# Softmax attention: the causal mask is added by VectorE in the row maximum, and masked scores are kept in SBUF

## The chip, the cores and the metric

One core of a Trainium2 chip runs the whole program. Its engines are TensorE (PE in the profile), VectorE (DVE), ScalarE (ACT), GpSimd (POOL) and SyncE (SP), which here issues the DMAs. The metric is the device time of one execution in microseconds (us), as the median of several runs.

## The reference

`x` is (8, 256, 512), the context as well, all in fp32. Four layers follow one another, each on the layer-normalised `x` and added back to it: linear attention, a ternary feed-forward layer, softmax attention, and a second ternary feed-forward layer. The change lies in the softmax attention. It has 16 query heads of 128 columns in 4 groups, and each group of 4 heads shares one key head and one value head:

```python
q, k = rms_norm(q, q_norm_w), rms_norm(k, k_norm_w)      # k_ctx too
q = q * cos + rotate_half(q) * sin                       # k too, k_ctx not
k_full = concatenate([k_ctx, k], axis=1)                 # 256 + 256 keys
causal = where(j > i, -inf, 0.0)
mask = concatenate([zeros((L, T)), causal], axis=1)      # context keys are never masked
scores = einsum('blhd,bmhd->bhlm', q, k_full) * scale + mask
out = einsum('bhlm,bmhd->blhd', softmax(scores), v_full)
return out.reshape(B, L, H * D) @ wo
```

## The kernel before

The four layers run one after another as phases with the prefixes a, b, c and d on their tensors; `softmax_attention_phase` is c. Nothing of one phase overlaps with the next. Order within a phase is written out by hand: each engine has its own program, its instructions run in that order, and semaphores join the engines.

Phase c runs over 4 head groups (g), and in each over 8 batch rows (b): 32 turns, numbered n. A turn does the attention of one batch row for the 4 heads of a group, and in between prepares keys, values and queries of turn n + 1. Products are made of pairs: each fp32 operand is held as a high part `_hi` and the rest `_lo`, and `pair_matmul` issues three products (hi hi, hi lo, lo hi). ScalarE copies the high part out of PSUM, then VectorE writes the difference (`lo_of`).

The 256 query rows are two tiles (tt) of 128. Tile 0 sees 384 keys (256 of the context and its own 128), tile 1 sees 512. A unit u = 0 to 3 is a tile and a pair of heads: u = 0, 1 are tile 0, u = 2, 3 are tile 1. Each unit has one PSUM area of 1024 columns (two banks, one for each head): `s_area` is pA, pB, pC, pD for u = 0, 1, 2, 3. The same areas serve later in the turn: pA for keys and values of the next turn and for the attention output, pB and pC for transposed probabilities, transposed queries and the output projection, pD for the queries and transposed keys of the next turn.

The way of a unit through the engines:

- TensorE, `scores`: for each of two heads three products of 384 or 512 columns. Before the third, a 128 x 128 product of the identity with `causal_r` (0, and -1e30 above the diagonal) adds the mask to the last 128 columns (L1255). Then `full["s"]`.
- VectorE, `row_max`: one TENSOR_REDUCE over both heads (L1628), then `n_bias` = -max * q_scale (L1633).
- ScalarE, `exps`: for each head, exp(q_scale * s + n_bias) from the PSUM area into `probs` in SBUF, with the row's sum (L1415); then `done["s"]`. It first waits until the previous turn's transposes have read `probs` (`full["pT"]`).
- VectorE, `invert` and `normalise`: 1 / sum, and `probs` times it (L1638, L1644).
- TensorE, `probs_T`: 128 x 128 transposes into pB or pC (L1265). ScalarE `probsT_hi` (L1424), VectorE `probsT_lo` (L1593). Then `values`, `oT_hi`, `oT_lo` and `project`.

TensorE's order in a turn is: scores 0 to 3; wait for `done["s"]` of u=0; keys and values of the next turn (pA); wait for `done["s"]` of u=1; `probs_T(0)`; wait for u=2; `probs_T(1)`; wait for u=3; query(0); wait for `probsT_lo(0)`, since `probs_T(2)` writes pB again; `probs_T(2)`; query(1); wait for `probsT_lo(1)`; `probs_T(3)`; values of both tiles; transposes of next keys and queries among the two projections.

VectorE's order is: `row_max(0)`, `row_max(1)`, invert and normalise 0, `row_max(2)`, invert and normalise 1, `row_max(3)`, `kv_squares(0)` (sums of squares `k_ss`, L1600, and `v_lo`, L1602), invert and normalise 2, rotation of the keys, invert and normalise 3, `kv_squares(1)`, key rows, `probsT_lo(0)`, more key rows, `probsT_lo(1)` to `(3)`, the differences of the output, keys and queries, and the two residual additions `y` (L1669). In the first turn of groups 1 to 3 (pos "start") `weight_lo("wo")` stands ahead of `probsT_lo(0)`. Before the first turn, ScalarE copies `ident` and `causal` to `ident_r` and `causal_r` (semaphore `tables`).

The functions that the diff touches:

Of the kernel before, what the change touches and what calls it, by code (L numbers as in the profile page):

```python
# [1073 lines left out]
def softmax_attention_phase(nc, d, stack, src, dst):  # L1074
# [18 lines left out]
    half, q_eps, k_eps = consts[:, 0:HG], consts[:, HG:2 * HG], consts[:, 2 * HG:2 * HG + 2]  # L1093
    ident, causal = t.sb("ident", [P, P]), t.sb("causal", [P, P])
    ident_r, causal_r = t.sb("ident_r", [P, P], F32R), t.sb("causal_r", [P, P], F32R)
    q_raw = t.sb("q_raw", [P, TB, HG * HD1])
    sq = t.sb("sq", [P, TB, HG * HD1])
    sq_k = t.sb("sq_k", [P, TB, HD1])
# [31 lines left out]
    loaded = t.sems("loaded", "const xn ctx res wq wkv wo")  # L1130
    init_done, tables, rope_w = t.sem("init_done"), t.sem("tables"), t.sem("rope_w")

# [28 lines left out]
    with nc.Block() as block:  # L1161
        @block.sync
        def _(sp):
# [17 lines left out]
            load_wq(0)  # L1181
            for name, dst_c in (("ident", ident), ("causal", causal), ("cos", cos), ("sin", sin)):
                sp.dma_start(dst_c[...], d[name]).then_inc(loaded["const"], 16)
# [36 lines left out]
        def _(pe):  # L1220
# [25 lines left out]
            def scores(u, n):  # L1246
                tt, pr = divmod(u, 2)
                kb = keys_of(tt)
                for j in range(2):
                    h = 2 * pr + j  # L1250
                    out = s_area[u][:, j * 512:j * 512 + kb * P]
                    for k, (x, z) in enumerate(((0, 0), (0, 1), (1, 0))):
                        if k == 2:

                            pe.matmul(out[:, (kb - 1) * P:kb * P], ident_r[:, :], causal_r[:, :], start=False, stop=False)  # L1255
                        mm = pe.matmul(out, qT[x][:, h, tt * P:tt * P + P], keysT[z][:, 0:kb, :].rearrange("p k c -> p (k c)"),
                                       start=(k == 0), stop=(k == 2))
                mm.then_inc(full["s"], 1)
# [30 lines left out]
            pe.wait_ge(loaded["const"], 16 * 10)  # L1289
            pe.wait_ge(tables, 2)  # L1290
            keys_T(0)
# [3 lines left out]
            def turn(g, b, n, pos, odd):  # L1295
# [11 lines left out]
                scores(3, n)  # L1307
                pe.wait_ge(done["s"], 4 * n + 1)
                if front:
# [41 lines left out]
        def _(act):  # L1351
# [26 lines left out]
            def square_q(m, tt):  # L1378
# [195 lines left out]
        def _(dve):  # L1574
# [49 lines left out]

            def row_max(u, n):
# [58 lines left out]
            qT_lo(1, 0)  # L1684
            weight_lo("wo", 4)

            def turn(g, b, n, pos, odd):
                first, front, prep = pos == "first", pos != "last", pos not in ("pen", "last")
                row_max(0, n)
                row_max(1, n)  # L1690
                invert(0, n)
                normalise(0, n)
                row_max(2, n)
                invert(1, n)
                normalise(1, n)
                row_max(3, n)
                if front:
# [115 lines left out]
```

## Time and profile before

| what | value |
|---|---|
| runs | 1873.45 us median of 3 (1872.12 to 1877.05) |
| profiled execution | 1877.31 us, its span 1875.3 us |
| busy over the span | PE 1711.7 us (91%), PEld 1384.4 (74%), DVE 1234.4 (66%), ACT 1040.3 (55%), POOL 843.6 (45%) |
| phase c | about 560 to 1605 us of the span |

"Busy" is time in which an engine has an instruction under way; PEld is TensorE's loading of weights. Matmuls are pipelined: a row's length runs from its issue to its modelled end, and the next one starts well before that end. What a matmul costs TensorE is therefore read from start to start. In a timeline each line is: start and length in us, engine, line of the kernel, operation, output<-inputs (partitions x elements, type); in brackets the idle time just ahead, and who ended it.

### The profile page before, as it was taken

To read this page: it belongs to the slowest core of one execution; us is meant where nothing else is said; L and a number is where in the kernel's file an instruction comes from. 1 tells how busy PE (TensorE), PEld (TensorE's weight loads), DVE (VectorE), ACT (ScalarE), POOL (GpSimd) and SP (SyncE) were. 2 spreads that over 40 slices of the span, in tenths; PEclk is the share of its full clock that TensorE was granted. 3 is DMA by queue.
4 is the path that set the end of the run, shared out by engine and by line. 5 is a ranking of instruction groups with operands and counts; after the bars stand their busy time and mean duration, and the time that the engine had idled before them with its cause. 6 is when DMAs were issued, how large, how long until landed. Compare 5 with 4: busy or idle time off the path is not lost. (4 is left out here: it accounts for less than half of the span.)

```text
span 1875.3 us, 30066 instructions
## 1 busy us (share of the span) xinstructions
PE 1711.7 (91%) x10212; PEld 1384.4 (74%) x10244; DVE 1234.4 (66%) x2293; ACT 1040.3 (55%) x2096; POOL 843.6 (45%) x869
## 2 busy tenths in 40 slices
PE   7999999599958999999999999999999999568897
PEld 7999998355537888888888888888888888424443
DVE  4334664399846766667666766766767576469995
ACT  5655444266736655646556565555656555246664
POOL 1111110155437363554636445363644535047876
PEclk9999998799988999999999999999999999889999
DMA  8744675423243222123221232212121220341221
GB/s 306 287 167 167 240 292 213 150 90 106 89 171 125 68 62 73 45 76 128 67 68 46 89 107 76 69 59 76 46 79 57 68 67 23 109 156 51 67 67 40
DMA packets 94211, 203.56 MB, mean 109 GB/s; under 512 B 8352, under 2 KB 42272, under 8 KB 89760
## 3 DMA queue, kind: packets, MB, share of 16 engines
q1 hardware_dynamic: 94112, 202.28, 30.5%
q8 instruction: 57, 0.93, 0.2%
q14 instruction: 42, 0.34, 0.1%
HBM read 157.30 MB, written 44.96 MB: 108 GB/s over the span
## 5 line engine op out<-in xcount | busy, mean ns | idle before, releaser
L1532 POOL TENSOR_TENSOR c_k_sse<-c_k_ss,c_consts 128x2 f32<-128x2 f32 x64 | 12.6, 197 | 464.7 <-DVE c_k_ss L1600 464.6
L1415 ACT ACTIVATE c_probs<-c_A,c_n_bias,c_q_scale 128x384 f32<-128x384 f32 x64 | 42.5, 667 | 153.6 <-DVE c_n_bias L1633 153.6
L1593 DVE TENSOR_TENSOR c_probsT_lo<-c_C,c_probsT_hi 128x768 fp32r<-128x768 f32 x64 | 69.7, 1089 | 74.6 <-ACT c_probsT_hi L1424 74.6
L1644 DVE TENSOR_SCALAR c_probs<-c_probs,c_p_inv 128x384 f32<-128x384 f32 (+1 forms) x256 | 104.6, 451 | 4.6
L63 PE MATMUL c_D<-c_wq_hi,c_xnT_hi 128*128 128x512 f32 x256 | 105.2, 411 | 0.0
L63 PE MATMUL c_A<-c_probsT_hi,c_v_hi 128*128 128x512 f32 x224 | 93.9, 419 | 11.3 <-DVE c_probsT_lo L1593 11.3
L63 PE MATMUL c_D<-c_wq_hi,c_xnT_lo 128*128 128x512 f32 x256 | 100.3, 392 | 0.0
L63 PE MATMUL c_D<-c_wq_lo,c_xnT_hi 128*128 128x512 f32 x256 | 100.0, 391 | 0.0
L1593 DVE TENSOR_TENSOR c_probsT_lo<-c_B,c_probsT_hi 128x768 fp32r<-128x768 f32 x64 | 69.7, 1089 | 37.1 <-ACT c_probsT_hi L1424 37.1
L1593 DVE TENSOR_TENSOR c_oT_lo<-c_A,c_oT_hi 128x512 fp32r<-128x512 f32 x64 | 43.9, 690 | 72.5 <-ACT c_oT_hi L1429 72.5
L63 PE MATMUL c_A<-c_probsT_hi,c_v_lo 128*128 128x512 f32 x224 | 88.8, 397 | 0.0
L63 PE MATMUL c_A<-c_probsT_lo,c_v_hi 128*128 128x512 f32 x224 | 88.7, 396 | 0.0
L1520 POOL TENSOR_TENSOR c_q_rows<-c_q_a,c_q_b 128x512 f32<-128x512 f32 x64 | 85.0, 1328 | 6.9 <-POOL c_q_b L1516 3.8
L1514 POOL TENSOR_TENSOR c_q_a<-c_q_raw,c_q_cos 128x512 f32<-128x512 f32 x64 | 86.3, 1349 | 2.0 <-ACT c_q_raw L1376 1.9
L63 PE MATMUL c_A<-c_wkv_hi,c_xnT_hi 128*128 128x256 f32 x256 | 73.1, 286 | 15.1 <-DVE c_wkv_lo L1579 14.7
L930 POOL TENSOR_TENSOR d_h<-d_gate,d_up 128x1024 f32<-128x1024 f32 x32 | 75.6, 2361 | 23.8 <-DVE d_up L1001 23.3
L1502 POOL TENSOR_TENSOR c_ctxT_lo<-c_raw_ctx,c_ctxT_hi 128x1024 fp32r<-128x1024 f32 x32 | 77.1, 2410 | 14.7 <-ACT c_ctxT_hi L1369 14.7
L827 PE MATMUL d_ps<-d_w_down,d_hqT 128*128 128x512 bf16 x241 | 57.2, 391 | 22.2 <-ACT d_hqT L877 20.5
L1386 ACT ACTIVATE c_sq<-c_q_raw 128x128 f32<-128x128 f32 x256 | 76.2, 303 | 0.0
L943 POOL TENSOR_TENSOR d_hq<-d_h,d_consts 128x1024 bf16<-128x1024 f32 x32 | 60.0, 1896 | 29.2 <-ACT d_h L891 29.2
L63 PE MATMUL c_A<-c_wkv_hi,c_xnT_lo 128*128 128x256 f32 x256 | 72.8, 285 | 0.0
L63 PE MATMUL c_A<-c_wkv_lo,c_xnT_hi 128*128 128x256 f32 x256 | 72.8, 284 | 0.0
(311 smaller groups left out, 6054.2 us busy)
## 6 DMA issues: line engine op xcount, KB each, us to landing
a_ffn_raw<-in_ffn_w SPq DMA_DIRECT2D x8, 3072.0 KB, 17.1
a_ffn_raw<-in_ffn_w SPq DMA_DIRECT2D x8, 2496.0 KB, 10.3
c_raw_xn<-xnT SPq DMA_DIRECT2D x64, 256.0 KB, 3.3
c_raw_ctx<-in_ctxT SPq DMA_DIRECT2D x32, 512.0 KB, 4.9
c_x_res<-xw SPq DMA_DIRECT2D x32, 512.0 KB, 3.7
xw<-c_y SPq DMA_DIRECT2D x32, 512.0 KB, 2.8
ffn_ternary<-a_ffn_out SPq DMA_DIRECT2D x4, 1536.0 KB, 15.2
ffn_ternary<-a_ffn_out SPq DMA_DIRECT2D x4, 1248.0 KB, 8.8
```

Of the source, the lines that this page charges most:

```text
L63: mm = pe.matmul(out, a, b, start=(k == 0), stop=(k == n - 1))
L827: mm = pe.matmul(y_ps, hqT[:, c, :], w_down[:, c, :], start=(c == 0), stop=(c == HC - 1))
L930: pool.tensor_tensor(hid(h, half_no), hid(gate, half_no), hid(up, half_no), ALU.mult).then_inc(hs["prod"], 1)
L943: pool.tensor_tensor(hid(hq, half_no), hid(h, half_no), magic.unsqueeze(2).broadcast_to([P, 2, Q4]), ALU.subtract).then_inc(hs["hq"], 1)
L1386: ins = act.activation(sq[:, tt, cols], q_raw[:, tt, cols], ACT.Square, scale=float(HD1) ** -0.5, accum_out=q_ss[:, tt, h:h + 1])
L1415: ins = act.activation(probs[:, u, j, 0:kb * P], s_area[u][:, j * 512:j * 512 + kb * P], ACT.Exp, bias=n_bias[:, u, j:j + 1], scale=q_scal ...
L1502: pool.tensor_tensor(flat(ctxT[1]), flat(raw_ctx), f32(flat(ctxT[0])), ALU.subtract).then_inc(done["ctx"], 1)
L1514: pool.tensor_tensor(q_a[:, :, :], rows, cos_w, ALU.mult)
L1520: pool.tensor_tensor(q_rows[:, tt, :], q_a[:, :, :].rearrange("p a b -> p (a b)"), q_b[:, :, :].rearrange("p a b -> p (a b)"), ALU.add).th ...
L1532: pool.tensor_tensor(k_sse[:, i, :], k_ss[:, i, :], k_eps, ALU.add).then_inc(lk["ssek"], 1)
L1593: dve.tensor_tensor(dst_pair[1], ps_ap, f32(dst_pair[0]), ALU.subtract).then_inc(out_sem, 1)
L1644: ins = dve.tensor_scalar(row, row, p_inv[:, u, j:j + 1], None, ALU.mult)
```

## The change

- The product with `causal_r` is gone from `scores`. `ident_r`, `causal_r` and the semaphore `tables` go with it.
- A table `mask` of 128 x 512 is in SBUF: zeros (GpSimd memset) and the causal block in its last 128 columns (DMA). A unit of kb key blocks takes its last kb * 128 columns.
- `row_max` is, for each unit, a two-column memset of `carrier` and, for each head, one `tensor_tensor_reduce`: it writes scores + mask to `probs` in SBUF and their maximum to `s_max`. VectorE now does the wait for the previous turn's transposes.
- `exps` reads `probs` and writes it in place.
- TensorE's waits for the exponentials (`done["s"]`) become waits for the maxima (`lk["max"]`), since nothing reads the area after the maximum.
- The squares of the queries (`sq`) have one buffer in place of two, and wait for those before.

```diff
@@ scores (TensorE)
-                        if k == 2:
-                            pe.matmul(out[:, (kb - 1) * P:kb * P], ident_r[:, :], causal_r[:, :], start=False, stop=False)
@@ turn (TensorE)
-                pe.wait_ge(done["s"], 4 * n + 1)
+                pe.wait_ge(lk["max"], 4 * n + 1)
...
-                pe.wait_ge(done["s"], 4 * n + 4)
+                pe.wait_ge(lk["max"], 4 * n + 4)
@@ square_q (ScalarE)
+                if not (isinstance(m, int) and m == 0) or tt:
+                    act.wait_ge(lk["ssq"], k - 1)
...
-                    ins = act.activation(sq[:, tt, cols], q_raw[:, tt, cols], ACT.Square, scale=float(HD1) ** -0.5,
+                    ins = act.activation(sq[:, cols], q_raw[:, tt, cols], ACT.Square, scale=float(HD1) ** -0.5,
@@ exps (ScalarE)
-                if not first:
-                    act.wait_ge(full["pT"], 4 * (n - 1) + u + 1)
...
-                    ins = act.activation(probs[:, u, j, 0:kb * P], s_area[u][:, j * 512:j * 512 + kb * P], ACT.Exp,
+                    ins = act.activation(probs[:, u, j, 0:kb * P], probs[:, u, j, 0:kb * P], ACT.Exp,
@@ before the first turn (ScalarE)
-            act.copy(ident_r[:, :], ident[:, :]).then_inc(tables, 1)
-            act.copy(causal_r[:, :], causal[:, :]).then_inc(tables, 1)
@@ before the first turn (GpSimd)
+            pool.memset(mask[:, 0:(KB - 1) * P], 0.0)
@@ row_max (VectorE)
+                if not first:
+                    dve.wait_ge(full["pT"], 4 * (n - 1) + u + 1)
                 dve.wait_ge(full["s"], 4 * n + u + 1)
-                dve.tensor_reduce(s_max[:, u, :], s_area[u][:, :].rearrange("p (j c) -> p j c", j=2)[:, :, 0:kb * P], AX.X, ALU.max)\
-                   .then_inc(lk["max"], 1)
+                dve.memset(carrier[:, :], 0.0)
+                for j in range(2):
+                    ins = dve.tensor_tensor_reduce(out=probs[:, u, j, 0:kb * P], in0=s_area[u][:, j * 512:j * 512 + kb * P],
+                                                   in1=mask[:, (KB - kb) * P:KB * P], scale=1.0, scalar=-3.0e38,
+                                                   op0=ALU.add, op1=ALU.max, accum_out=s_max[:, u, j:j + 1])
+                ins.then_inc(lk["max"], 1)
```

## Rows read from the trace of the kernel before

**Rows 1.** Stretch: start:end, length, busy PE PEld DVE ACT POOL, PEclk, DMA.
```profile
560.00:1595.00 1035.00, 1005.83 (x5879) 876.27 (x5878) 697.33 (x1388) 604.23 (x1553) 532.07 (x577) 0.99 0.22 72
```

**Rows 2.** Timeline, TensorE scores, one inner turn: start, length in us.
```profile
908.02 0.34 PE L1256 MATMUL c_A<-c_keysT_hi,c_qT_hi 128*128 128x384 f32 x1
908.20 0.34 PE L1256 MATMUL c_A<-c_keysT_lo,c_qT_hi 128*128 128x384 f32 x1
908.38 0.22 PE L1255 MATMUL c_A<-c_causal_r,c_ident_r 128*128 128x128 f32 x1
...
908.66 0.33 PE L1256 MATMUL c_A<-c_keysT_hi,c_qT_hi 128*128 128x384 f32 x1
...
910.57 0.40 PE L1256 MATMUL c_C<-c_keysT_hi,c_qT_hi 128*128 128x512 f32 x1
910.80 0.40 PE L1256 MATMUL c_C<-c_keysT_lo,c_qT_hi 128*128 128x512 f32 x1
...
911.38 0.39 PE L1256 MATMUL c_C<-c_keysT_hi,c_qT_hi 128*128 128x512 f32 x1
```

**Rows 3.** Timeline, TensorE, same turn: transposes u=2, second value product.
```profile
923.61 1.04 PE L1265 MATMUL c_B<-c_ident,c_probs 128*128 128x128 f32 x8
...
930.71 0.47 PE L63 MATMUL c_A<-c_probsT_hi,c_v_hi 128*128 128x512 f32 x1 [0.37 <-DVE c_probsT_lo L1593]
```

**Rows 4.** Timeline, VectorE, same stretch; idle before, its releaser, in brackets.
```profile
902.54 0.68 DVE L1593 TENSOR_TENSOR c_keysT_lo<-c_D,c_keysT_hi 128x512 fp32r<-128x512 f32 x1
903.13 0.68 DVE L1593 TENSOR_TENSOR c_qT_lo<-c_B,c_qT_hi 128x512 fp32r<-128x512 f32 x1
...
909.49 0.96 DVE L1628 TENSOR_REDUCE c_s_max<-c_A 128x2 f32<-128x768 f32 x1 [0.58 <-PE c_A L1256]
...
912.33 0.17 DVE L1638 RECIPROCAL c_p_inv<-c_p_sum 128x2 f32<-128x2 f32 x1 [0.41 <-ACT c_probs L1415]
...
917.36 0.42 DVE L1600 TENSOR_REDUCE c_k_ss<-c_sq_k 128x2 f32<-128x256 f32 x1 [0.47 <-ACT c_sq_k L1396]
...
922.25 0.95 DVE L1593 TENSOR_TENSOR c_probsT_lo<-c_B,c_probsT_hi 128x768 fp32r<-128x768 f32 x1
...
929.34 1.23 DVE L1593 TENSOR_TENSOR c_probsT_lo<-c_C,c_probsT_hi 128x1024 fp32r<-128x1024 f32 x1 [2.39 <-ACT c_probsT_hi L1424]
```

**Rows 5.** VectorE groups by shape: busy us, mean ns of one, idle before.
```profile
L1628 DVE TENSOR_REDUCE c_s_max<-c_C 128x2 f32<-128x1024 f32 x32 | 39.0, 1219 | 0.0
...
L1628 DVE TENSOR_REDUCE c_s_max<-c_A 128x2 f32<-128x768 f32 x32 | 30.7, 958 | 20.0 <-PE c_A L1256 17.5 <-PE c_B L1256 2.5
...
L1602 DVE TENSOR_TENSOR c_v_lo<-c_A,c_v_hi 128x256 fp32r<-128x256 f32 x64 | 26.6, 416 | 0.0
L1669 DVE TENSOR_TENSOR c_y<-c_C,c_x_res 128x512 f32<-128x512 f32 x32 | 22.1, 692 | 46.6 <-PE c_C L63 46.6
...
L1633 DVE SCALAR_TENSOR_TENSOR c_n_bias<-c_s_max,c_q_scale 128x2 f32<-128x2 f32 x128 | 20.7, 162 | 6.7
...
L1061 DVE SCALAR_TENSOR_TENSOR b_y<-b_ps,b_h_dq,b_x_res 128x512 f32<-128x512 f32 x16 | 12.0, 750 | 9.0 <-PE b_ps L827 7.1 <-issue 1.8
```

**Rows 6.** Timeline, VectorE, first FFN stage: a memset between two instructions.
```profile
395.85 0.69 DVE L954 BATCH_NORM_STATS2 b_stats<-b_x_ln 128x6 f32<-128x512 f32 x1
396.57 0.18 DVE L957 BATCH_NORM_AGGREGATE b_moments<-b_stats 128x2 f32<-128x6 f32 x1
```

**Rows 7.** ScalarE groups, 1024-column copies: from SBUF, and from PSUM.
```profile
L1369 ACT CAST c_ctxT_hi<-c_raw_ctx 128x1024 fp32r<-128x1024 f32 x32 | 34.0, 1062 | 0.0
...
L1424 ACT CAST c_probsT_hi<-c_B 128x1024 fp32r<-128x1024 f32 x32 | 32.6, 1018 | 14.8 <-PE c_B L1265 14.8
```

**Rows 8.** Waits: waiter <- waited for: total us, times, longest us.
```profile
ACT c_sq_k L1396 <- PE c_A L63: 41.1, 59, 0.9
```

**Rows 9.** Timeline, TensorE, transposes u=2 in a group's first turn.
```profile
858.61 1.09 PE L1265 MATMUL c_B<-c_ident,c_probs 128*128 128x128 f32 x8 [1.76 <-DVE c_probsT_lo L1593]
```

**Rows 10.** Timeline, TensorE, before the first turn: transposed queries.
```profile
572.20 1.12 PE L1243 MATMUL c_C<-c_ident,c_q_rows 128*128 128x128 f32 x4 [3.83 <-POOL c_q_rows L1520]
```

More of the change, by code:

```diff
@@ L1093, in softmax_attention_phase @@
     half, q_eps, k_eps = consts[:, 0:HG], consts[:, HG:2 * HG], consts[:, 2 * HG:2 * HG + 2]
-    ident, causal = t.sb("ident", [P, P]), t.sb("causal", [P, P])
-    ident_r, causal_r = t.sb("ident_r", [P, P], F32R), t.sb("causal_r", [P, P], F32R)
+    ident = t.sb("ident", [P, P])
+    mask = t.sb("mask", [P, KB * P])
+    carrier = t.sb("carrier", [P, 2])
     q_raw = t.sb("q_raw", [P, TB, HG * HD1])
-    sq = t.sb("sq", [P, TB, HG * HD1])
+    sq = t.sb("sq", [P, HG * HD1])
     sq_k = t.sb("sq_k", [P, TB, HD1])
@@ L1130, in softmax_attention_phase @@
     loaded = t.sems("loaded", "const xn ctx res wq wkv wo")
-    init_done, tables, rope_w = t.sem("init_done"), t.sem("tables"), t.sem("rope_w")
+    init_done, rope_w = t.sem("init_done"), t.sem("rope_w")
     lk = t.sems("lk", "ssq sseq scq qb sqk ssk ssek rk ka krot max bias pinv p")
@@ L1181, in _ @@
             load_wq(0)
-            for name, dst_c in (("ident", ident), ("causal", causal), ("cos", cos), ("sin", sin)):
+            for name, dst_c in (("ident", ident), ("causal", mask[:, (KB - 1) * P:KB * P]), ("cos", cos), ("sin", sin)):
                 sp.dma_start(dst_c[...], d[name]).then_inc(loaded["const"], 16)
@@ L1289, in _ @@
             pe.wait_ge(loaded["const"], 16 * 10)
-            pe.wait_ge(tables, 2)
             keys_T(0)
@@ L1317, in turn @@
                     keys_values(kv_ps[1], ctxT, wkv_ctx, "kv_ctx")
-                pe.wait_ge(done["s"], 4 * n + 2)
+                pe.wait_ge(lk["max"], 4 * n + 2)
                 probs_T(0, n)
-                pe.wait_ge(done["s"], 4 * n + 3)
+                pe.wait_ge(lk["max"], 4 * n + 3)
                 probs_T(1, n)
-                pe.wait_ge(done["s"], 4 * n + 4)
+                pe.wait_ge(lk["max"], 4 * n + 4)
                 if front:
@@ L1623, in ctx_rows, with row_max @@
                 ins.then_inc(done["kv_ctx"], 1)
-            def row_max(u, n):
+            def row_max(u, n, first):
                 kb = keys_of(u // 2)
+                if not first:
+                    dve.wait_ge(full["pT"], 4 * (n - 1) + u + 1)
                 dve.wait_ge(full["s"], 4 * n + u + 1)
-                dve.tensor_reduce(s_max[:, u, :], s_area[u][:, :].rearrange("p (j c) -> p j c", j=2)[:, :, 0:kb * P], AX.X, ALU.max)\
-                   .then_inc(lk["max"], 1)
+                dve.memset(carrier[:, :], 0.0)
[4 more added lines that the diff above has]
+                ins.then_inc(lk["max"], 1)
                 dve.wait_ge(lk["max"], 4 * n + u + 1)
@@ L1685, in _ @@
             weight_lo("wo", 4)
+            dve.wait_ge(init_done, 1)
+            dve.wait_ge(loaded["const"], 16 * 10)
             def turn(g, b, n, pos, odd):
                 first, front, prep = pos == "first", pos != "last", pos not in ("pen", "last")
-                row_max(0, n)
-                row_max(1, n)
+                row_max(0, n, first)
+                row_max(1, n, first)
                 invert(0, n)
                 normalise(0, n)
-                row_max(2, n)
+                row_max(2, n, first)
                 invert(1, n)
                 normalise(1, n)
-                row_max(3, n)
+                row_max(3, n, first)
                 if front:
```

## The prediction

> **What bounds the kernel now.** I read three views, the last one closest. Busy time by stretch [rows 1]: in the 1035 us of the softmax attention TensorE is busy 97%, at a granted clock of 0.99, VectorE 67%. The 32 turns take about 1035 / 32 = 32.3 us each. TensorE sets this stage, but VectorE is no idle partner: it works in bursts. The timeline of one inner turn then shows which VectorE instructions stand close to TensorE's path. TensorE goes without a gap from the scores (908.02) through both key and value products to the transposes of probabilities of unit u=2 at 923.61 [rows 2, 3]. It loses 0.37 us, once, before the second value product, for `probsT_lo(3)` [rows 3, 4]. That chain (transposes, ScalarE copy, VectorE difference) starts from TensorE itself and moves with it, so it stays. The near one is u=2: TensorE must have `probsT_lo(0)`, which VectorE ends at 922.25 + 0.95 = 923.20 [rows 4]. The hand-over from VectorE to TensorE is 0.14 us (929.34 + 1.23 = 930.57, then 930.71) [rows 3, 4], so it is ready at 923.34, and TensorE comes at 923.61: 0.27 us of slack.
>
> **What TensorE saves.** A head of 384 columns goes 908.02, 908.20, mask 908.38, third product, next head 908.66: 0.64 us, where three plain products would be 3 x 0.177 = 0.53. A head of 512 takes 910.57 to 911.38 = 0.81 against 3 x 0.23 = 0.69 [rows 2]. So a mask product costs 0.11 to 0.12 us of the path, not the 0.22 us of its row: it issues quickly, and the product behind it is spaced wider. Eight in a turn: 4 x 0.11 + 4 x 0.115 = 0.90 us. If nothing else came late this would be 29 us over 32 turns. The first unit's scores are complete two masks, 0.22 us, earlier.
>
> **What VectorE pays.** One TENSOR_REDUCE (0.96 us for 2 x 384 columns, 1.22 us for 2 x 512 [rows 5]) becomes a memset and two fused instructions that read PSUM and SBUF, write SBUF and keep a maximum. The trace has no such instruction. From below it is priced like a TENSOR_TENSOR on PSUM and SBUF: 0.69 us for 512 columns, 0.42 for 256, so 0.55 for 384 [rows 5]; two of them without a wait stand 0.10 us closer than their length (902.54 to 903.13 is 0.59 at a length of 0.68 to 0.69) [rows 4]. I take the next nearest row, SCALAR_TENSOR_TENSOR on PSUM and SBUF, 0.75 us for 512 [rows 5]: like the new instruction it has a second operation behind the first. That is 0.06 more, so 0.61 for 384. From above: a separate read-out of the maximum behind each, between 0.06 us (0.16 less the 0.10 of overlap) and the whole 0.16 us of a two-column instruction (`n_bias`, [rows 5]); and, farther, half rate, which adds as much as the columns stream in: (0.692 - 0.416) / 256 = 1.07 ns each [rows 5], some 0.40 us for 384 and 0.53 for 512. The memset costs about 0.02 us: with one in between, an instruction starts 0.03 us behind the end of the one it waits for (395.85 + 0.69 = 396.54, then 396.57) [rows 6].
>
> So the maximum of u=0 takes 0.02 + 0.51 + 0.61 = 1.14 us, hence +0.19 with rounding; those of u=2 and u=3 take 0.02 + 0.65 + 0.75 = 1.42, hence +0.21 each. That of u=1 grows by 0.19 too, but VectorE waits 0.41 us for the first exponential behind it [rows 4], which swallows it.
>
> ScalarE's exponentials now read SBUF in place of PSUM: a 1024-column copy takes 1.062 us from SBUF and 1.018 from PSUM [rows 7], so 0.04 each, 0.08 for the two of u=0 that VectorE waits for; the lower bound is 0. Those of u=2 end about when VectorE is through with u=3 and hide.
>
> **The sum for a turn.** Delay of `probsT_lo(0)`: scores earlier -0.22; maxima on the chain X = 0.19 + 0.21 + 0.21 = 0.61; exponentials +0.08; and the 0.47 us that VectorE idles before `k_ss` at 917.36 [rows 4] goes, because ScalarE's squares there wait for TensorE [rows 8], which is now earlier: -0.47. Together X - 0.61 = 0.00: VectorE delivers at the old time. TensorE comes 0.90 us earlier with a slack of 0.27, so it waits 0.90 - 0.27 + X - 0.61 = X + 0.02 = 0.63 us. What is left is 0.88 - X = 0.27 us a turn: a new wait takes 0.63 of the 0.90 us.
>
> Turns differ. In the three first turns of groups 1 to 3, VectorE's `weight_lo("wo")` lies in the same chain and TensorE already waits 1.76 us there [rows 9]; their change is X - 0.61 = 0. In the last turn nothing of the next row block covers the longer VectorE chain; I put 1 us against it, 0 to 2. 28 turns x 0.27 = 7.6, less 1, is 7 us.
>
> **Edits that cost nothing.** Areas are released by the maximum in place of the exponential: TensorE reaches the key product, both transposes and the query product without a wait already [rows 2, 3], and the maxima end before it also on the shorter path: that of u=3 ends before `k_ss` at 917.36 [rows 4], and the query product, 12 x 0.23 us ahead of 923.61, starts near 920.8 now and 919.9 after. The wait for the previous turn's transposes moves from ScalarE to VectorE's queue; it was met in the turn before. Squares in one buffer: the next unit waits for ScalarE's own earlier ones. Before the first turn, two ScalarE copies and a TensorE wait go and a GpSimd memset comes; TensorE waits there for GpSimd's rotated queries [rows 10], whose chain starts with a load, so I take 0, within 1 us. SyncE's queue is unchanged.
>
> From its own 1877.31 us (span 1875.3) the profiled execution would come to 1870; it lies 3.9 us above the median of the runs, 1873.45, and the same 7 us off the median give 1866.
>
> **Rivals.**
> A, VectorE cheap. At TENSOR_TENSOR's price X = 0.07 + 0.08 + 0.08 = 0.23 and the exponentials unchanged: 0.88 + 0.08 - 0.23 = 0.73 us a turn, 28 x 0.73 = 20, and 1 from the group starts: 1852. For it: nearly all of that length is streaming, and a maximum on the fly need not cost time. Against it: the two-operation row is 0.06 longer.
> B, the other side: the reduction's result is read out separately, six times on the chain. The gain turns at X = 0.88, that is 0.27 / 6 = 0.045 us more for each fused instruction than I take. At 0.10 each X = 1.21: 28 x 0.33 = 9, group starts 3 x 0.6 = 2, last turn 1: 1885. At the whole 0.16, X = 1.57: 19 + 3 + 1, 1897; at 0.06, X = 0.97: 1878. For it: on ScalarE the sums of the exponentials do come in rows of their own; against it: VectorE's own reduction shows none, and the first end of the price is only just over the turning point.
> C, half rate: X = 0.61 + 0.80 + 1.07 + 1.07 = 3.55, so 28 x 2.67 = 75, group starts 3 x 2.9 = 9, and the maximum of u=1 (+0.99) outgrows its 0.41 of cover, 0.5 x 31 = 16: 1974. Against it: instructions on one PSUM and one SBUF source run at full rate [rows 5].
>
> The Trainium skill has a rule on either side here. DVE: opcode table, instruction layouts, handler registers and perf-mode slots, § 6 Datapath and trigger behaviour: a stage that reads its own previous result runs without a bubble, while a result led back to an earlier stage costs cycles on each element, as in the scan instruction at half throughput. A running maximum in one stage would be the forecast or A, one led back would be C; no row of before shows either. VectorE: DVE Perf Modes, § Two Vector instructions with no wait between them, says that an instruction which also writes out its accumulator is two, the main one and an accumulator read; by that rule B comes out, near 1878 to 1897.
>
> **How the numbers follow.** Forecast 0.40 (X from 0.45 to 0.80, so 1862 to 1872), A 0.20, B 0.31, C 0.06, 0.03 for anything else. The measurement tells no change from one of 0.3%, 5.6 us: faster is below 1867.8, slower above 1879.1. Faster: 0.24 of the forecast, 0.19 of A: 0.43. Slower: 0.21 of B, 0.06 of C and 0.03 of the rest: 0.30. The same: 0.27. The range is 1852 to 1890: it takes in A and B up to 0.12 us a read-out, and leaves out C, the end of B and what lies below A. One size that I can't see decides between cases of both signs, so the forecast stands on that instruction's price more than on the path.
>
> **What would show it.** In the profile after: no matmuls at L1255's place and scores 0.90 us shorter a turn; fused instructions of 0.61 and 0.75 us, without a read-out row (with one: B); `probsT_lo(0)` at the old distance from the first maximum; a new wait of about 0.6 us of TensorE's `c_ident, c_probs` transposes for `probsT_lo`, in 28 turns; the 0.37 us wait unchanged; VectorE's idle before `k_ss` gone. The prediction is wrong if a fused instruction is off by over 0.05 us, or if TensorE waits in another place: at the release of an area, or for GpSimd's rotated queries.

## Result and profile after

| | before | after |
|---|---|---|
| runs timed side by side | 1874.75 us median (1872.12 to 1877.05) | 1856.29 us median (1854.74 to 1857.76) |
| profiled execution, its span | 1877.31, 1875.3 us | 1857.41, 1855.3 us |
| busy over the span | PE 1711.7, DVE 1234.4, ACT 1040.3, POOL 843.6 us | PE 1686.2, DVE 1244.6, ACT 1047.3, POOL 835.6 us |
| instructions | 30066 | 30020 |

The changed kernel takes 0.9901 of the time before, 95% interval 0.9885 to 0.9917: 18.5 us less, where 7 were forecast.

Busy time of the softmax attention (start:end, length, then busy us of PE, PEld, DVE, ACT, POOL, granted clock, DMA), which answers to [rows 1]:

```profile
560.00:1577.00 1017.00, 983.11 (x5639) 849.53 (x5638) 708.04 (x1885) 612.74 (x1556) 524.64 (x578) 0.99 0.23 73
```

It is still TensorE's stage at 97%. Both stretches end at the start of the last turn, which goes on to 1625 us before (not to 1605, as the table ahead has it) and to 1606 us after. TensorE's timeline of the scores (start and length in us), the counterpart of [rows 2]:

```profile
930.16 0.34 PE L1254 MATMUL c_A<-c_keysT_hi,c_qT_hi 128*128 128x384 f32 x1
930.34 0.34 PE L1254 MATMUL c_A<-c_keysT_lo,c_qT_hi 128*128 128x384 f32 x1
930.51 0.34 PE L1254 MATMUL c_A<-c_keysT_hi,c_qT_lo 128*128 128x384 f32 x1
930.69 0.35 PE L1254 MATMUL c_A<-c_keysT_hi,c_qT_hi 128*128 128x384 f32 x1
```

A head of 384 columns now takes 930.69 - 930.16 = 0.53 us in place of 0.64. VectorE's groups by shape (busy us, mean ns of one, idle before) answer to [rows 5]:

```profile
L1629 DVE CUSTOM_DVE_ANT_0 c_probs<-c_C,c_mask 128x512 f32<-128x512 f32 x64 | 41.5, 685 | 0.0
...
L1629 DVE CUSTOM_DVE_ANT_0 c_probs<-c_B,c_mask 128x384 f32<-128x384 f32 x64 | 33.2, 555 | 0.0
L1629 DVE CUSTOM_DVE_ANT_0 c_probs<-c_A,c_mask 128x384 f32<-128x384 f32 x64 | 33.0, 553 | 8.6 <-issue 8.6
...
L1629 DVE DVE_READ_ACCUMULATOR2_ANT c_s_max<- 128x1 f32 x256 | 21.3, 83 | 0.0
```

The fused instruction takes the time of a TENSOR_TENSOR on PSUM and SBUF, 0.555 and 0.685 us, and a row of its own reads the maximum out, 83 ns long. What a maximum costs the engine stands in the timeline of one inner turn (n = 10, the turn of [rows 2] to [rows 4]), which answers to [rows 4]:

```profile
899.68 0.55 DVE L1629 CUSTOM_DVE_ANT_0 c_probs<-c_A,c_mask 128x384 f32<-128x384 f32 x1 [0.39 <-issue]
...
900.86 0.16 DVE L1636 SCALAR_TENSOR_TENSOR c_n_bias<-c_s_max,c_q_scale 128x2 f32<-128x2 f32 x1
...
903.45 0.69 DVE L1629 CUSTOM_DVE_ANT_0 c_probs<-c_C,c_mask 128x512 f32<-128x512 f32 x1
903.48 0.06 DVE L1627 MEMSET c_carrier<- 128x2 f32 x1
904.07 0.08 DVE L1629 DVE_READ_ACCUMULATOR2_ANT c_s_max<- 128x1 f32 x1
904.07 0.69 DVE L1629 CUSTOM_DVE_ANT_0 c_probs<-c_C,c_mask 128x512 f32<-128x512 f32 x1
904.68 0.08 DVE L1629 DVE_READ_ACCUMULATOR2_ANT c_s_max<- 128x1 f32 x1
904.88 0.16 DVE L1636 SCALAR_TENSOR_TENSOR c_n_bias<-c_s_max,c_q_scale 128x2 f32<-128x2 f32 x1
...
907.29 0.42 DVE L1596 TENSOR_REDUCE c_k_ss<-c_sq_k 128x2 f32<-128x256 f32 x1
...
912.18 0.95 DVE L1589 TENSOR_TENSOR c_probsT_lo<-c_B,c_probsT_hi 128x768 fp32r<-128x768 f32 x1
```

The first read-out and the second fused instruction start in the same moment, 904.07, and the second read-out ends with its fused instruction's row (904.68 + 0.08 = 904.07 + 0.69 = 904.76): no read-out shows a cost of its own. The same places before the change, VectorE's timeline:

```profile
910.59 0.16 DVE L1633 SCALAR_TENSOR_TENSOR c_n_bias<-c_s_max,c_q_scale 128x2 f32<-128x2 f32 x1
...
913.20 1.22 DVE L1628 TENSOR_REDUCE c_s_max<-c_C 128x2 f32<-128x1024 f32 x1
914.54 0.16 DVE L1633 SCALAR_TENSOR_TENSOR c_n_bias<-c_s_max,c_q_scale 128x2 f32<-128x2 f32 x1
```

From the maximum's start to `n_bias` u=2 takes 904.88 - 903.45 = 1.43 us, where before it was 914.54 - 913.20 = 1.34; u=0 takes 900.86 - 899.68 = 1.18, before 910.59 - 909.49 = 1.10. The idle before `k_ss` is gone. On TensorE, same turn, the rows that answer to [rows 3]:

```profile
913.18 1.09 PE L1263 MATMUL c_B<-c_ident,c_probs 128*128 128x128 f32 x8
...
920.37 0.47 PE L63 MATMUL c_A<-c_probsT_hi,c_v_hi 128*128 128x512 f32 x1 [0.36 <-DVE c_probsT_lo L1589]
```

The transposes of u=2 carry no wait long enough to be shown. `probsT_lo(0)` ends at 912.18 + 0.95 = 913.13 and they start 0.05 us later; the last query product, started at 912.86, would have let them begin near 913.11. The two engines meet within 0.1 us. That is so in the even plain turns, all but n = 30. In the odd ones the transposes start 0.23 us behind the last query product, as before the change: VectorE has `probsT_lo(0)` ready 0.18 us earlier there (14.53 against 14.71 us behind the start of the scores, means of the plain turns).

**Where the time went, by turns.** I took every turn from the start of its scores to the start of the next ones, in the two profiled executions. Of the 31 such intervals (n = 0 to 30), 23 are plain ones; the others are the first turn, the last turns of row groups 0 to 2 with `weight_lo("wq")` in them (n = 6, 14, 22: seventh turns below), the first turns of groups 1 to 3 (n = 8, 16, 24), and n = 15.

| turns | before, us | after, us | change of the sum |
|---|---|---|---|
| 23 plain ones, mean | 32.47 | 31.65 | -18.8 |
| first turn of all | 36.07 | 36.38 | +0.3 |
| seventh turns, n = 6, 14, 22 | 37.27, 33.76, 33.78 | 32.94, 36.71, 33.04 | -2.1 |
| first turns of groups, n = 8, 16, 24 | 34.44, 35.47, 34.40 | 33.96, 38.03, 33.82 | +1.5 |
| n = 15 | 32.76 | 32.56 | -0.2 |

Together -19.3. The last turn, from its scores to its last output product, is 0.1 us shorter (27.17 to 27.05), and the span differs by 20.0. The change is the plain turn: 0.82 us each in the mean, 0.74 in the 9 even ones and 0.87 in the 14 odd ones.

### The profile page after: what moved, and what is told of

The parts are those of the page before. It is cut to its first block and busy times, and to the rows that moved or that the text cites. A ratio compares the mean times of both kernels' runs of the same rounds, so it can differ in the third digit from the quotient of the medians.

```text
span 1855.3 us, 30020 instructions
## 1 busy us (share of the span) xinstructions
PE 1686.2 (91%) x9956; PEld 1353.9 (73%) x9988; DVE 1244.6 (67%) x2805; ACT 1047.3 (56%) x2094; POOL 835.6 (45%) x870
## 5 line engine op out<-in xcount | busy, mean ns | idle before, releaser
L1412 ACT ACTIVATE c_probs<-c_probs,c_n_bias,c_q_scale 128x384 f32<-128x384 f32 (+1 forms) x256 | 192.5, 753 | 187.6 <-DVE c_n_bias L1636 185.9
L1263 PE MATMUL c_B<-c_ident,c_probs 128*128 128x128 f32 x448 | 62.1, 280 | 13.9 <-DVE c_probsT_lo L1589 13.6
L521 POOL TENSOR_TENSOR a_ctxT_lo<-a_ctx_raw,a_ctxT_hi 128x1024 fp32r<-128x1024 f32 x8 | 18.8, 2348 | 120.5 <-ACT a_ctxT_hi L425 120.5
```

What stands on the lines that cost most here:

```text
L1263: mm = pe.transpose(t_area[u][:, o:o + P], probs[:, u, j, k * P:k * P + P], ident[:, :])
L1412: ins = act.activation(probs[:, u, j, 0:kb * P], probs[:, u, j, 0:kb * P], ACT.Exp, bias=n_bias[:, u, j:j + 1], scale=q_scale[:, u // 2, h ...
```

## Experiments

Ratios are to the kernel before, run beside each on the same chip, with their 95% interval. "Plain turn" is the mean of the 23 as above; before it is 32.47 and after 31.65 us.

**1. How much do the mask products cost TensorE by themselves?** The kernel before without the mask product; so masked positions are not masked and take part in the softmax.

```diff
-                        if k == 2:
-                            pe.matmul(out[:, (kb - 1) * P:kb * P], ident_r[:, :], causal_r[:, :], start=False, stop=False)
```

> The kernel before without the mask product on TensorE; the causal mask is left out, VectorE's TENSOR_REDUCE and all else as before. Theory T (VectorE's chain to probsT_lo(0) sets what is left): with the old reduction that chain gets 0.69 us earlier a turn and TensorE 0.90 us with 0.27 to 0.36 us of slack, so no wait: 28 x 0.90 + 3 x 0.69 = 27 us off, 1848 us. Rival R (a mask product is worth less than its spacing, and the change of VectorE costs nothing): the same time as the changed kernel, 1856 us.

Measured: 1849.68 us, ratio 0.9865 (0.9839 to 0.9890). Plain turn 31.54, so 0.93 us for eight masks, 0.116 each; the plain turns have no wait at the transposes of u=2. All of the masks' gain arrives. The changed kernel is 0.11 us a plain turn (2.5 us in 23) and 6.6 us in all above this one: that is the whole price of VectorE's part, and more than half of it lies outside the plain turns.

**2. Only VectorE's part.** The changed kernel with the mask product back on TensorE (the mask is then added twice).

```diff
+                        if k == 2:
+                            pe.matmul(out[:, (kb - 1) * P:kb * P], ident_r[:, :], causal_r[:, :], start=False, stop=False)
```

> The changed kernel with the mask product still on TensorE (added twice; masked scores stay masked): VectorE's part alone. Theory T: X is 0.15 us and VectorE has the 0.27 us slack and the 0.47 us idle before k_ss, so nothing comes late: 1875 us, within 2. Rival R2 (part of the gain of the change is VectorE's or the earlier release of areas): under 1872 us. Third, the forecast's price of X = 0.61: also hidden here, so 1875.

Measured: 1881.43 us, ratio 1.0039 (1.0026 to 1.0051), 6 us above my expectation. The plain turn is 32.48, as before; the excess sits in the seventh turns, all three 35.93 us. In each, the timeline of GpSimd has the addition that ends the rotated queries at 3.40 us, in place of its usual 1.3:

```profile
802.39 3.40 POOL L1522 TENSOR_TENSOR c_q_rows<-c_q_a,c_q_b 128x512 f32<-128x512 f32 x1
...
1334.83 3.41 POOL L1522 TENSOR_TENSOR c_q_rows<-c_q_a,c_q_b 128x512 f32<-128x512 f32 x1
```

The kernel before shows what that is. In its seventh turn n = 6 (timelines of GpSimd, VectorE and TensorE):

```profile
800.53 3.40 POOL L1520 TENSOR_TENSOR c_q_rows<-c_q_a,c_q_b 128x512 f32<-128x512 f32 x1
800.52 2.29 DVE L1579 TENSOR_TENSOR c_wq_lo<-c_raw_wq,c_wq_hi 128x2048 fp32r<-128x2048 f32 x1 [0.24 <-ACT c_wq_hi L1356]
803.98 1.11 PE L1243 MATMUL c_C<-c_ident,c_q_rows 128*128 128x128 f32 x4 [2.41 <-POOL c_q_rows L1520]
```

and in n = 22:

```profile
1331.36 1.29 POOL L1520 TENSOR_TENSOR c_q_rows<-c_q_a,c_q_b 128x512 f32<-128x512 f32 x1
1331.39 3.41 DVE L1579 TENSOR_TENSOR c_wq_lo<-c_raw_wq,c_wq_hi 128x2048 fp32r<-128x2048 f32 x1 [0.28 <-ACT c_wq_hi L1356]
1332.71 0.66 PE L1243 MATMUL c_C<-c_ident,c_q_rows 128*128 128x128 f32 x4 [0.28 <-POOL c_q_rows L1520]
```

The two start within 0.03 us of each other, and one of them runs at its own length while the other takes 3.4 us. If GpSimd's is the long one, TensorE waits 2.4 us and the turn takes 37.27 us; if VectorE's is, 33.78. The changed kernel lost this once too, in n = 14 (1053.50, 3.39 us on GpSimd; turn 36.71).

Which of the two is long follows from the order of their starts. The seventh turns of both kernels and of experiments 1 to 4 have 18 such pairs. In ten GpSimd's addition is long, and there VectorE's instruction starts up to 0.03 us ahead of it or level with it (at most 0.003 us behind). In eight VectorE's is long, and there it starts 0.008 to 0.03 us behind GpSimd's. So the one that starts first runs and the other waits for it.

What it costs depends on TensorE's clock too. Behind the 2.4 us wait the turn is 2.1 us longer where the granted clock stays at 1.00 (35.93 in this experiment against the 33.8 of experiment 7), and 3.5 to 3.7 us longer where it falls, as in n = 6 of the kernel before. The clock by stretch (columns as in [rows 1], the clock third from the end), there and in this experiment:

```profile
804.00:807.00 3.00, 3.00 (x10) 2.55 (x10) 0.69 (x1) 0.59 (x1) 1.10 (x2) 0.51 0.03 5
...
806.00:809.00 3.00, 3.00 (x16) 2.50 (x16) 0.69 (x1) 0.59 (x1) 1.01 (x1) 1.00 0.02 5
```

So 2 to 3.7 us a turn hang on a few hundredths of a microsecond. Experiments 5 to 7 take that out.

**3. Does VectorE's chain set the end?** The changed kernel with more work in the chain: the memset ahead of the maxima of u=2 and u=3 is 224 columns wide.

```diff
-    carrier = t.sb("carrier", [P, 2])
+    carrier = t.sb("carrier", [P, 224])
...
-                dve.memset(carrier[:, :], 0.0)
+                dve.memset(carrier[:, 0:224 if u > 1 else 2], 0.0)
```

> The changed kernel with the memset ahead of the maxima of u=2 and u=3 widened from 2 to 224 columns, about 0.2 us more each, so that X comes near the 0.61 us of the forecast. Theory T (slope 1: TensorE already waits): 28 x 0.4 + 1 = 12 us more, 1868 us, a wait of 0.4 to 0.5 us of the transposes of u=2 for probsT_lo(0). Rival R3 (VectorE still has room): 1856 to 1859 us.

Measured: 1869.89 us, ratio 0.9972 (0.9960 to 0.9985). The memset's row is 0.24 us, and the fused instruction behind it starts 0.17 us after it, so the dose was about 0.33 us a turn. The plain turn grew by 0.27, to 31.92: the even turns by 0.30, the odd ones, where VectorE had room left, by 0.26. The wait of the forecast is there, in the even turns:

```profile
922.09 1.09 PE L1263 MATMUL c_B<-c_ident,c_probs 128*128 128x128 f32 x8 [0.27 <-DVE c_probsT_lo L1589]
```

The profiled executions are 18.2 us apart (1875.63 and 1857.41). 23 x 0.27 is 6.2 of that; 8.4 are the seventh turns, which all three lost the collision (36.97, 37.08, 37.09), where in the changed kernel one did; and 2.7 lie ahead of the first scores (576.28 against 573.56), where the two kernels are the same. Over the 12 profiled executions that start lies anywhere from 570.6 to 576.3 us.

**4. Is the earlier release of the areas worth anything?** The changed kernel, with TensorE waiting for the exponentials again.

```diff
-                pe.wait_ge(lk["max"], 4 * n + 1)
+                pe.wait_ge(done["s"], 4 * n + 1)
```

(the same at `4 * n + 2`, `+ 3` and `+ 4`)

> The changed kernel with TensorE's four waits put back from the maximum to the exponential. Theory T: the exponentials end before TensorE comes (u=0 near 0.9 us before the key product), so 1856 us, no change. Rival R4 (the earlier release gives part of the gain, at the key product): 1859 to 1875 us.

Measured: 1854.51 us, ratio 0.9903 (0.9876 to 0.9931); plain turn 31.67. No difference from the changed kernel that could be told. Ahead of the last turn only two waits of TensorE for exponentials appear, 2.0 us in the first turn of all (where the changed kernel waits 1.3 us for GpSimd) and 1.5 us in n = 16. The waits for `probsT_lo(0)` in the same turns are shorter, 0.37 in place of 1.89 and 2.65 in place of 3.30, and neither turn is longer.

**5 to 7. The same comparison without the collision.** In the seventh turn `weight_lo("wq")` moves behind `residual(0)` on VectorE: in the kernel before (5), in the changed one (6), and in the changed one with the mask product kept (7).

```diff
+                residual(0, n, first)
                 ...
-                residual(0, n, first)
```

> The kernel before, with VectorE's weight_lo(wq) in the three seventh turns of a group moved behind the first residual. In the trace of before it ran beside GpSimd's last addition of the rotated queries, and one of the two took 3.4 us (2.29 and 1.30 alone); where GpSimd lost, TensorE waited 2.4 us. Theory P (who loses is chance, and it is what makes those turns 33.8 or 37.3 us): three turns of at most 33.8 us, no q_rows row of 3.4 us, 1874 less 0 to 7, say 1870 us, runs closer together. Rival P2 (those turns are long for another reason, the weight copies on ScalarE): turns of 36 to 37 us remain, 1874 us.

> The changed kernel with the same move. Theory T with P: plain turns stay at 31.6 to 31.75 us (before: 32.47), so it is 28 x 0.8 = 22 us, less 2 us in the first turns of the groups, below the kernel before with the move: 1850 us. Rival: the jumps of the long turns favoured the changed kernel and the true gain is 15 us or less, 1855 us or more.

> The changed kernel with the mask product kept on TensorE (added twice) and the same move. Theory T: VectorE's part is hidden in plain turns (32.5 us), so it equals the kernel before with the move within 3 us, about 1871 us; the 7 us that the run without the move was above the kernel before were mostly turns where GpSimd lost. Rival V (VectorE's part costs on its own, wherever): 1877 us again.

| | median us | ratio | plain turn | seventh turns |
|---|---|---|---|---|
| 5, before | 1871.85 | 0.9981 (0.9963 to 0.9999) | 32.47 | 33.76 to 33.78 |
| 6, after | 1856.08 | 0.9900 (0.9871 to 0.9928) | 31.67 | 32.96 to 33.07 |
| 7, after, mask kept | 1874.65 | 1.0007 (0.9995 to 1.0020) | 32.49 | 33.79 to 33.80 |

Experiment 5 came out as expected (3.7 us below the kernel before, where 0 to 7 were forecast), and 7 lies 2.8 us above 5, within the 3 us expected. Experiment 6 is 6 us above its 1850 us and in its rival's range, though not for the rival's reason. In 5 the rotated queries' addition takes at most 1.60 us. 7 against 2 is 6.8 us less, so the miss of experiment 2 was the collision. 5 to 6 is 15.8 us: 23 x 0.80 = 18.4 in the plain turns and some 2.2 in the seventh ones, less the 2.0 us that the first turns of groups give back. All 31 turns together are 19.0 us shorter, near the 20 expected; but the profiled execution of 6 reaches its first scores 3.2 us later than that of 5 (574.89 against 571.70), ahead of the change. In the first turns of groups VectorE sets the turn, as [rows 9] said, and TensorE, done earlier, waits longer for `probsT_lo(0)`. What that does differs from execution to execution:

| kernel | wait in n = 8, 16, 24, us | turn, us |
|---|---|---|
| before | 1.76, 2.46, 1.68 | 34.44, 35.47, 34.40 |
| experiment 5 | 1.75, 2.46, 1.68 | 34.44, 36.93, 34.37 |
| after | 2.14, 3.30, 2.03 | 33.96, 38.03, 33.82 |
| experiment 4 | 2.12, 2.65, 2.04 | 33.94, 36.29, 35.43 |
| experiment 6 | 2.15, 3.54, 2.04 | 35.52, 36.74, 35.43 |

TensorE's timeline and the granted clock by stretch (columns as in [rows 1], the clock third from the end) tell the cases apart. The changed kernel in n = 8 and then in n = 16:

```profile
849.82 1.09 PE L1263 MATMUL c_B<-c_ident,c_probs 128*128 128x128 f32 x8 [2.14 <-DVE c_probsT_lo L1589]
...
849.00:853.00 4.00, 3.18 (x18) 2.78 (x19) 3.15 (x5) 2.08 (x10) 4.00 (x3) 1.00 0.78 262
...
1112.62 1.76 PE L1263 MATMUL c_B<-c_ident,c_probs 128*128 128x128 f32 x7 [3.30 <-DVE c_probsT_lo L1589]
...
1113.00:1117.00 4.00, 4.00 (x15) 3.42 (x14) 2.17 (x3) 2.18 (x9) 3.84 (x5) 0.50 0.59 238
```

Experiment 6 in n = 8:

```profile
851.19 1.34 PE L1263 MATMUL c_B<-c_ident,c_probs 128*128 128x128 f32 x8 [2.15 <-DVE c_probsT_lo L1589]
...
852.00:856.00 4.00, 4.00 (x13) 3.21 (x12) 1.74 (x2) 2.19 (x9) 3.84 (x5) 0.59 0.53 223
```

Behind the 3.30 us the granted clock is 0.50, the 1.2 GHz level, in all of the 4 us shown (0.53 in the mean of 1112 to 1119). Behind 2.14 us it stayed at 1.00, behind 2.15 us in the other kernel it fell to 0.59 in the mean of 4 us, and that turn is 35.52 - 33.96 = 1.56 us longer. So with waits of 2.03 to 2.15 us the turn is 33.8 to 34.0 us where the clock stays (three of the six in the table) and 35.4 to 35.5 in the other three. Of the four waits of 1.68 to 1.76 us none was followed by such a turn. The length of the wait doesn't decide it: behind the same 2.46 us in n = 16 the clock stayed in the kernel before (35.47) and fell in experiment 5 (36.93), and in experiment 10 it stayed behind 2.96 us:

```profile
854.71 1.09 PE L1263 MATMUL c_B<-c_ident,c_probs 128*128 128x128 f32 x8 [2.96 <-DVE c_probsT_lo L1589]
...
855.00:859.00 4.00, 4.00 (x26) 3.46 (x25) 2.26 (x3) 2.60 (x10) 3.84 (x5) 1.00 0.65 244
```

The turn n = 16 is the longest of the three everywhere. VectorE's first maximum is late there: it starts 2.28 to 3.61 us behind the first score product in the 12 profiled executions, and at most 1.63 us in turns 1 to 31 otherwise. In the kernel before, VectorE's timeline in n = 16 (first score product at 1104.41):

```profile
1107.46 0.96 DVE L1628 TENSOR_REDUCE c_s_max<-c_A 128x2 f32<-128x768 f32 x1 [2.46 <-PE c_B L1256]
```

The scores it waits for are issued by 1105.78, where the ones of `c_B` begin. By the kernel's loops, n = 16 is the one turn that begins with the loop over groups 1 and 2 coming round; what holds VectorE there the trace doesn't name.

**8. Use what the profile showed.** From experiment 6: the transposes of the next turn's keys and of the queries' first half go ahead of the second value product, which then no longer waits 0.36 us.

```diff
                 if front:
                     pe.wait_ge(done["kv_ctx"], n + 2)
-                values(1, n, odd)
-                if front:
                     keys_T(n + 1)
+                    pe.wait_ge(done["pT"], 4 * n + 3)
                     queries_T(0, n + 1)
+                values(1, n, odd)
```

The added wait is there because the queries' transposes write pB, which `probsT_lo(2)` reads.

> The changed kernel with the move of weight_lo(wq), and TensorE's transposes of the next keys and of the first tile's queries put ahead of the second value product. TensorE waits 0.37 us by the row, some 0.5 us from start to start, before that product for probsT_lo(3); the transposes take 0.44 + 0.35 us and their inputs are there. Theory: the wait goes in 31 turns, 31 x 0.5 = 15 us below the same kernel without it, 1835 us. Rival (the queries rotated by GpSimd or the wait for probsT_lo(0) then come late by as much): under 5 us of gain, 1846 to 1850 us.

Measured: 1835.47 us, ratio 0.9799 (0.9768 to 0.9830); plain turn 31.04. The list of TensorE's waits (waiter <- waited for: total us, times, longest us) shows the row of 31 waits gone. First the changed kernel:

```profile
PE c_A L63 <- DVE c_wkv_lo L1575: 15.4, 1, 15.4
...
PE c_B L1263 <- DVE c_probsT_lo L1589: 13.6, 5, 4.3
...
PE c_A L63 <- DVE c_probsT_lo L1589: 11.4, 31, 0.4
```

Then experiment 8, the only row left of `c_A`'s products:

```profile
PE c_A L63 <- DVE c_wkv_lo L1575: 15.2, 1, 15.2
```

The turn gains 0.63 us, more than the wait's 0.36. In one turn of each, from start to start, the value products take 5.04 us in place of 5.57, that is 0.53 (the wait and the slower restart behind it), and the first output product, with no transposes directly ahead of it, 2.80 in place of 2.89.

**9. The first turns too.** From 8: `weights_hi("wo")` and `weight_lo("wo")` go later in the first turns of groups, behind `ctx_hi` and `probsT_lo(1)`, and out of the part ahead of the first turn.

```diff
-                if pos == "start":
-                    weight_lo("wo", 4 * g + 4)
                 ...
+                if pos in ("first", "start"):
+                    weight_lo("wo", 4 * g + 4)
```

> The reordered kernel with the high and low parts of wo made later in the first turn of each group: ScalarE's behind its context copy, VectorE's behind probsT_lo(1), in place of ahead of probsT_lo(0). Theory S (VectorE's 2.3 us there is what TensorE waits for at probsT_lo(0), 2.0 to 4.3 us in the first turns of a group, and the 4.3 us wait brings TensorE's clock down to 0.50): no such wait, first turns near 31.5 us in place of 33.2 to 37.2, 10 us less, 1825 us. Rival (VectorE's later chain, probsT_lo(2) and (3), takes the wait over): 1832 us or more.

Measured: 1831.33 us, ratio 0.9764 (0.9744 to 0.9784), between the two ends expected and next to the rival's 1832. Of the waits of 1.85 to 4.3 us at `probsT_lo(0)` one of 0.83 is left, and between the first turn and the last the clock falls nowhere. The turn of group 2 went from 37.15 to 34.06 us (1.3 us of it go with VectorE's first maximum, which comes 2.28 us behind the first score product in place of 3.54), the first of all from 35.13 to 34.91, and the other two from 33.32 and 33.19 to 33.09 and 32.91: not to the 31.5 expected. For the moved instruction meets another of GpSimd's, at 592.42, 844.67, 1099.27 and 1351.47 us; timelines of both and of TensorE:

```profile
844.67 2.73 DVE L1574 TENSOR_TENSOR c_wo_lo<-c_raw_wo,c_wo_hi 128x2048 fp32r<-128x2048 f32 x1
845.21 3.35 POOL L1509 TENSOR_TENSOR c_q_a<-c_q_raw,c_q_cos 128x512 f32<-128x512 f32 x1
...
851.54 0.63 PE L1244 MATMUL c_B<-c_ident,c_q_rows 128*128 128x128 f32 x4 [0.87 <-POOL c_q_rows L1515]
...
858.43 0.66 PE L1244 MATMUL c_C<-c_ident,c_q_rows 128*128 128x128 f32 x4 [0.67 <-POOL c_q_rows L1515]
```

It has the lowest median of this study, 2.4% below the kernel before; its interval overlaps that of experiment 8, so the times alone don't part the two.

**10. A larger dose, past the turning point.** Experiment 6 with memsets of 448 columns, so some 0.7 us more a turn in VectorE's chain.

```diff
-    carrier = t.sb("carrier", [P, 2])
+    carrier = t.sb("carrier", [P, 448])
...
-                dve.memset(carrier[:, :], 0.0)
+                dve.memset(carrier[:, 0:448 if u > 1 else 2], 0.0)
```

> The changed kernel with weight_lo(wq) moved and the memset ahead of the maxima of u=2 and u=3 widened to 448 columns, 0.4 us more each by the 0.17 us that 224 columns added. Theory T (slope 1 from the point reached now): plain turns of 31.67 + 0.75 = 32.4 us, as long as those of the kernel before, and with longer waits in the first turns 1856 + 23 = 1879 us. Rival (VectorE's idle in later parts of the turn takes up some of it): half of that, 1868 us.

Measured: 1878.37 us, ratio 1.0024 (1.0011 to 1.0038); plain turn 32.40, 0.73 more than in 6. VectorE's and TensorE's timelines:

```profile
909.09 0.43 DVE L1627 MEMSET c_carrier<- 128x448 f32 x1
909.44 0.63 DVE L1629 CUSTOM_DVE_ANT_0 c_probs<-c_C,c_mask 128x512 f32<-128x512 f32 x1
...
919.52 1.09 PE L1263 MATMUL c_B<-c_ident,c_probs 128*128 128x128 f32 x8 [0.75 <-DVE c_probsT_lo L1589]
```

The memset delays the fused instruction by 0.35 us, twice a turn 0.70: what is put into VectorE's chain comes out in the turn, one for one. With it the whole gain of the change is used up. The forecast's path was right. Its turning point was too low: with X = 0.26 (below) + 0.70 = 0.96, past the 0.88 that it had said, the plain turn is still 0.07 us below the old one.

## Why the prediction was right in sign and wrong in size

**Right: TensorE's side.** 0.90 us a turn for eight masks; experiment 1 measured 0.93. The second value product kept its 0.36 us wait, the idle of 0.47 before `k_ss` went, and the areas' earlier release brought nothing (experiment 4). The path was named rightly as well, `probsT_lo(0)` to the transposes of u=2: experiments 3 and 10 put 0.33 and 0.70 us into it and got 0.27 and 0.73 out of the turn.

**Wrong: the price of the maxima, X.** The step that failed is "I take the next nearest row, SCALAR_TENSOR_TENSOR". Two operations per element had no price: the fused instruction takes 0.555 and 0.685 us, not 0.61 and 0.75, both off by more than the 0.05 us that the prediction had set as its sign of being wrong. It cannot be told from a TENSOR_TENSOR. X was put at 0.19 + 0.21 + 0.21 = 0.61. In the turn shown, start to `n_bias`, it is:

| | before | after | change | forecast |
|---|---|---|---|---|
| u=0 | 1.10 | 1.18 | +0.08 | +0.19 |
| u=2 | 1.34 | 1.43 | +0.09 | +0.21 |
| u=3 | 1.25 | 1.34 | +0.09 | +0.21 |

X = 0.26, close to the 0.23 of rival A. A TENSOR_REDUCE of two heads already cost nearly two TENSOR_TENSORs [rows 5], and neither read-out adds to the fused rows. In the odd turns the lengths differ (u=0: 0.99 and 1.07, u=2: 1.25 and 1.34), but the changes are the same.

**Wrong: the slack.** I took 0.14 us of hand-over from VectorE to the transposes, from the row of a value product. To the transposes it is 0.05: 913.13 to 913.18 after, and before, in a first turn, 858.55 to 858.61. The slack was 0.36 us, not 0.27.

**Wrong, by 0.10: the exponentials.** +0.08 was taken from a pair of copies. ScalarE's groups by shape, before:

```profile
L1415 ACT ACTIVATE c_probs<-c_A,c_n_bias,c_q_scale 128x384 f32<-128x384 f32 x64 | 42.5, 667 | 153.6 <-DVE c_n_bias L1633 153.6
```

and after:

```profile
L1412 ACT ACTIVATE c_probs<-c_probs,c_n_bias,c_q_scale 128x384 f32<-128x384 f32 x128 | 89.1, 698 | 150.3 <-DVE c_n_bias L1636 150.3
```

31 ns more each from SBUF; in the timelines the pair takes 1.50 in place of 1.43 us, so the size was about right. But in the turn shown ScalarE also starts sooner behind `n_bias`, 0.19 us in place of 0.29, and from `n_bias` to VectorE's first reciprocal it is 902.58 - 900.86 = 1.72 us, before 912.33 - 910.59 = 1.74: -0.02 on the path, where +0.08 was put. In the odd turns it is +0.08, as forecast.

**The sum once more, with these sizes.** For the turn shown. Delay of `probsT_lo(0)`: the first maximum starts 1.28 us behind the scores in place of 1.47, -0.19; then +0.26, -0.02, and -0.51 for the idle before `k_ss` (from `n_bias` of u=3 it is 0.12 us in place of 0.63). Together -0.46; its end stands 14.73 us behind the start of the scores, before 15.18, so -0.45. TensorE comes 0.92 earlier with 0.36 of slack: 0.92 - 0.36 - 0.45 = 0.11 us are lost. The wait was forecast at 0.63: of the 0.52 too much, 0.35 are X, 0.10 the exponentials and 0.09 the hand-over; the rest nearly cancels.

The sum doesn't give the turn. 0.92 - 0.11 = 0.81 looks like the 0.82 of the mean by luck: the turn shown gains 0.71 (32.47 to 31.76), since another 0.1 us is lost behind the transposes, first in their slower restart. In the odd turns `probsT_lo(0)` comes 0.63 us earlier than before in the mean, more than the 0.92 - 0.36 = 0.56 that TensorE needs, so nothing is lost at the transposes, and 0.87 us are gained. The mean of 0.82 is 9 turns of the one kind and 14 of the other. The forecast, made from one even turn, had 0.27 for both.

**Turns.** "28 turns" were 23 plain ones and the seventh ones, which do gain alike once the collision is out (0.7 to 0.8 each from experiment 5 to 6). What was said of the first turns of groups, "their change is X - 0.61 = 0", is a gain of 0.45 each with X = 0.26 and the exponentials as measured, and two of the three did gain 0.48 and 0.58. What the forecast had no price for is the clock behind TensorE's longer wait: the third lost 2.56 us, and in experiments 4 and 6 such turns lost 1.5 us each. I had counted TensorE's wait as free time. The last turn was right: its waits grew from 4.87 to 5.97 us, 1.1 against the "1" put there, and which sets off the masks' 0.9. The first turn of all, taken as 0 within 1, gave +0.3.

**The rivals.** A was nearest, 0.73 us a turn and 1852; measured 0.82 and 1856. B is there by its mechanism and not by its price: there is a read-out row behind each fused instruction, but it adds nothing that shows, X stays below the turning point, and the sign too. C is out: 1.07 ns a column between 384 and 512 columns would be 2.1 at half rate, and the rows give (685 - 555) / 128 = 1.02.

The Trainium skill's page DVE: opcode table, instruction layouts, handler registers and perf-mode slots, § 6 Datapath and trigger behaviour, says that a stage that reads its own previous result runs without a bubble; by that rule a running maximum costs nothing, and this trace agrees at 685 ns for 512 columns. Its page VectorE: DVE Perf Modes, § Two Vector instructions with no wait between them, says that an instruction which also writes out its accumulator is two, the main one and an accumulator read. The trace agrees here too, 256 rows of 83 ns; that they would add to the path, which was my reading and gave rival B, it does not bear out: the next fused instruction starts with the read-out, at 904.07.

**What stays open.** Why TensorE's clock falls behind one wait of 2.1 us and not behind another, or behind one of 2.96. What makes VectorE's first maximum late in n = 16, by 0.9 to 2.3 us. And why the plain turns differ, even and odd, in VectorE's short waits.

## To carry to other kernels

Where the chance of a change hangs on one instruction that the trace doesn't have, price it by the bare streaming row of the same operands, with a second operation behind the first as the upper case, and measure it before the rest is worked out to hundredths; a dose on the same chain, as in experiments 3 and 10, then tells how much room is left. Compare a turn with the same turn of the other kernel: here even and odd turns differ by as much as the terms of the sum. An engine that comes earlier to a wait set by another gains nothing there, and TensorE can lose clock. A short wait in every turn is worth independent work moved ahead of it: 0.6 us a turn here, nearly as much as the change itself.

## What the runs showed of the hardware

- Two SBUF-to-SBUF TENSOR_TENSOR instructions, VectorE's 128x2048 (2.29 us alone) and GpSimd's 128x512 (1.3 us alone), started within 0.03 us of each other, take 2.29 and 3.40 or 3.41 and 1.29 us: the one that starts later waits out much of the other, in all 18 pairs, to within 0.003 us. It was seen at `weight_lo("wq")`, again at `weight_lo("wo")` in experiment 9 (2.73 and 3.35), and at `weight_lo("wo")` in the first turn (3.38 to 3.40 us on VectorE beside 3.33 to 3.34 on GpSimd, in both kernels).
- TensorE's granted clock, in a stage that is busy to 97%, fell to 0.50, the 1.2 GHz level, behind single waits of 2.04 to 4.69 us in some executions, and stayed at 1.00 behind waits of 2.03 to 2.96 us in others. Where 4 us go at 0.59 in the mean, the turn is some 1.5 us longer.
- A matmul of 128 columns, row length 0.22 us, costs 0.116 us of the path; a wait with a row of 0.36 us costs 0.53 to the next start, and the product behind it is spaced 0.30 us in place of 0.23.
- The fused add and maximum (`tensor_tensor_reduce`, reading PSUM and SBUF, fp32) takes 0.555 us for 384 columns and 0.685 for 512, as a TENSOR_TENSOR does; its read-out of 83 ns lies inside the rows of the fused instructions.
